# Causal mask added in place in PSUM before a plain maximum, with a new order of the work and early maxima for the first step

### What is the reference?

```python
scores = einsum('bhqd,bhkd->bhqk', qc, k) * scale
scores = where(k_pos > q_pos, -inf, scores)
m = max(scores, axis=-1)
p = softmax(scores - m, axis=-1)
oc = einsum('bhqk,bhkd->bhqd', p, v)
```

### Which lines change?

The mask becomes a 128x128 float32 square. On a diagonal job VectorE adds it in place to the last 128 columns of both heads in one operation, waits for that, and takes the maximum of both heads with the operation that the other jobs use. In the planner the estimated cost of a diagonal job and four parameters of the order are changed. The first step's maxima are turned right after they are made, and the stores of the second block's queries and keys (`send`) come behind the first step's maxima on SyncE's queue.

```diff
-LEAD = (12000, 11000, 8000, 8000)
-PATIENCE = 100
+LEAD = (12000, 8000, 10000, 6000)
+PATIENCE = 200
 HOLD = 20
-EAGER = 4
-LATENCY = 450
+EAGER = 6
+LATENCY = 500
...
-            slots[m % 2] = clock["vector"] = max(clock["vector"], clock["tensor"] + LATENCY) + 2.08 * w + 64 + 64 * (c == B)
+            slots[m % 2] = clock["vector"] = max(clock["vector"], clock["tensor"] + LATENCY) + 2.08 * w + 64 + 420 * (c == B)
...
     plan, tail = make_plan(NB, G)
+
+    plan.remove(("maxrows", 0))
+    plan.insert(plan.index(("maxima", 0)) + 1, ("maxrows", 0))
...
-        mask_qk = sb("mask_qk", [P, BLK], BF16)
+        mask_qk = sb("mask_qk", [P, P], F32)
...
             stack_q(0, slice(2, PAIRS), q_stacked[0])
             stack_k(0, slice(2, PAIRS), k_stacked[0])
-            send(0, 1)
-            send(1, 1)
             for it in plan:
...
                     if s == 0:
+                        send(0, 1)
+                        send(1, 1)
                         stack_q(1, slice(0, PAIRS), q_stacked[1])
                         stack_k(1, slice(0, PAIRS), k_stacked[1])
...
-            pool.affine_select(out=mask_qk[:, BLK - P:BLK], in_=mask_qk[:, BLK - P:BLK], compare_op=ALU.is_ge, fill=MASKED,
+            pool.affine_select(out=mask_qk[:, :], in_=mask_qk[:, :], compare_op=ALU.is_ge, fill=MASKED,
                                base=0, pattern=[[-1, P]], channel_multiplier=1).then_inc(pool_step, 1)
...
                     dve.wait_ge(scores_ready, m + 1)
-                    if c < B:
-                        dve.tensor_reduce(out=part_max[:, s % 2, t, 2 * hp:2 * hp + 2, c], in_=score_ps[:, m % 2, :, 0:w],
-                                          axis=AX.X, op=ALU.max).then_inc(scores_read, 1)
-                    else:
+                    if c == B:
                         if m == 0:
                             dve.wait_ge(pool_step, 4)
-                        for i in range(2):
-                            here = score_ps[:, m % 2, i, 0:w]
-                            last = dve.tensor_tensor_reduce(out=here, in0=here, in1=mask_qk[:, BLK - w:BLK], scale=1.0, scalar=LOWEST,
-                                                            op0=ALU.add, op1=ALU.max,
-                                                            accum_out=part_max[:, s % 2, t, 2 * hp + i:2 * hp + i + 1, c])
-                        last.then_inc(scores_read, 1)
+                        square = score_ps[:, m % 2, :, w - P:w]
+                        dve.tensor_tensor(square, square, mask_qk[:, :].rearrange("p (a k) -> p a k", a=1).to_broadcast([P, 2, P]),
+                                          ALU.add).then_inc(scores_masked, 1)
+                        masked += 1
+                        dve.wait_ge(scores_masked, masked)
+                    dve.tensor_reduce(out=part_max[:, s % 2, t, 2 * hp:2 * hp + 2, c], in_=score_ps[:, m % 2, :, 0:w],
+                                      axis=AX.X, op=ALU.max).then_inc(scores_read, 1)
```

More of the change, by code:

```diff
@@ L18 @@
 MASKED = -1.0e30
-LOWEST = -3.0e38
 LN_EPS = 1e-5
 HALVES = 2
-LEAD = (12000, 11000, 8000, 8000)
-PATIENCE = 100
+LEAD = (12000, 8000, 10000, 6000)
+PATIENCE = 200
 HOLD = 20
-EAGER = 4
-LATENCY = 450
+EAGER = 6
+LATENCY = 500
 SPLIT_MAXIMA = 1600
@@ L477, in block_kernel @@
         scores_ready = sem("scores_ready")
+        scores_masked = sem("scores_masked")
         scores_read = sem("scores_read")
@@ L949, in _ @@
             dve.memset(q_stack[:, 0, :, :].bitcast(F32), 0.0).then_inc(q_filled, 1)
+            masked = 0
             for it in plan:
```

### What does the profiler show before the change?

One profiled execution on the slowest core, in us unless ns is written; L12 is line 12 of the kernel. 1 busy time (PEld: TensorE's weight loads), 2 busy tenths in 40 slices (PEclk: granted clock), 3 DMA queues, 4 the chain that ended last, 5 costly groups with the idle time before them and its releaser, 6 DMA issues.

```text
span 596.8 us, 10274 instructions
## 1 busy us (share of the span) xinstructions
PE 524.4 (88%) x3241; PEld 242.6 (41%) x3241; DVE 463.1 (78%) x1125; ACT 351.7 (59%) x803; POOL 141.4 (24%) x218
## 2 busy tenths in 40 slices
PE   5457889999999998999999999999998999998880
PEld 3233444444444444443333433444434335664460
DVE  3666699989999987988899998988963525767683
ACT  3014566565666664667677776776787984331450
POOL 9801120212011101020101001002013157224744
PEclk9757699999999998999999999999999999999995
DMA  6637000471101281100000000000001012221223
GB/s 153 145 107 117 3 1 2 110 135 29 29 1 29 59 141 45 29 2 29 2 0 29 2 0 29 1 1 2 2 1 38 19 34 57 45 56 34 44 68 92
DMA packets 21749, 25.70 MB, mean 43 GB/s; under 512 B 2993, under 2 KB 18105, under 8 KB 21177
## 3 DMA queue, kind: packets, MB, share of 16 engines
q1 hardware_dynamic: 19728, 21.77, 16.0%
q0 software_dynamic: 1536, 3.15, 2.9%
q10 hardware_dynamic: 432, 0.13, 0.1%
HBM read 16.39 MB, written 8.26 MB: 41 GB/s over the span
## 4 chain that ended last, share of the span: by engine, by line
PE 59%; DVE 12%; DMA 9%; ACT 7%; issue 5%; SPq 3%; POOL 3%; POOLq 0%; ACTq 0%; DVEq 0%
PE out_ps L1293 20%; PE ring_ps L1276 16%; PE score_ps L1255 10%; ACT probs L857 6%; DMA q_stack<-max_rows 5%; DVE part_max L979 4%; DVE score_ps L986 3%; PE score_ps L1382 3%; DMA k_stack<-parts_dram 2%; SPq L600 1%; PE ring_ps L1399 1%; PE ring_ps L1302 1%; PE ring_ps L1263 1%; POOL after_k L802 1%; PE score_ps L1334 1%
## 5 line engine op out<-in xcount | busy, mean ns | idle before, releaser
L857 ACT ACTIVATE probs<-ring_ps 128x512 f32<-128x512 f32 (+3 forms) x611 | 280.5, 541 | 129.2 <-PE ring_ps L1276 127.8
L979 DVE TENSOR_REDUCE part_max<-score_ps 128x2 f32<-128x1024 f32 x192 | 227.3, 1221 | 28.8 <-PE score_ps L1255 27.4
L1276 PE MATMUL ring_ps<-q_stack,k_stack 64*128 64x512 f32 (+3 forms) x611 | 184.3, 425 | 20.7 <-ACT probs L857 12.2
L1255 PE MATMUL score_ps<-k_stack,q_stack 64*128 64x512 f32 (+3 forms) x640 | 154.1, 435 | 19.9 <-DMA k_stack<-parts_dram 10.1
L1293 PE MATMUL out_ps<-probs,v_aug 128*32 128x512 f32 (+3 forms) x1280 | 153.8, 553 | 2.4 <-POOL probs L728 2.1
L1276 PEld LDWEIGHTS ring_ps<-q_stack,k_stack 64*128 64x128 f32 x611 | 89.1, 190 | 125.6 <-ACT probs L857 102.7
L986 DVE CUSTOM_DVE_ANT_0 score_ps<-score_ps,mask_qk 128x128 f32<-128x128 f32 (+3 forms) x256 | 118.9, 519 | 22.6 <-PE score_ps L1255 22.0
L1255 PEld LDWEIGHTS score_ps<-k_stack,q_stack 64*128 64x128 f32 x640 | 74.3, 195 | 91.1 <-DVE part_max L986 30.8
L728 POOL TENSOR_SCALAR_AFFINE_SELECT probs<-probs 128x512 f32<-128x512 f32 x64 | 40.6, 634 | 170.5 <-ACT probs L857 170.3
L1293 PEld LDWEIGHTS out_ps<-probs,v_aug 128*32 128x32 f32 x1280 | 25.5, 109 | 38.5 <-issue 17.5
L789 POOL DMA_INDIRECT qk_parts<-xs_dram,after_q x30 | 30.8, 1025 | 25.7 <-DVE after_q L1118 17.9
(11 more groups left out here) (175 smaller groups left out, 402.9 us busy)
## 6 DMA issues: line engine op xcount, KB each, us to landing
parts_dram<-qk_parts SPq DMA_DIRECT2D x16, 256.0 KB, 3.5
q_stack<-parts_dram SPq DMA_DIRECT2D x12, 256.0 KB
k_stack<-parts_dram SPq DMA_DIRECT2D x6, 512.0 KB, 14.2
sorted_dram<-after_q SPq DMA_DIRECT2D x30, 64.0 KB, 1.5
x_sb<-in_L_attn_x_dram SPq DMA_DIRECT2D x4, 256.0 KB, 5.7
q_stack<-max_rows SPq DMA_DIRECT2D x64, 4.0 KB
w_gu<-n_L_ffn_expert_gate_dram SPq DMA_DIRECT2D x8, 128.0 KB, 2.1
w_gu<-in_L_ffn_expert_up_dram SPq DMA_DIRECT2D x8, 128.0 KB, 2.4
```

The lines of the kernel that those rows point to most:

```text
L857: act.activation(probs[:, n % RING, 0:w], bank(it)[:, 0:w], ACT.Exp, scale=SCALE).then_inc(probs_ready, 1)
L979: dve.tensor_reduce(out=part_max[:, s % 2, t, 2 * hp:2 * hp + 2, c], in_=score_ps[:, m % 2, :, 0:w], axis=AX.X, op=ALU.max).then_inc(score ...
L1255: last = mm(score_ps[:, m % 2, i, 0:w], q_stack[rows, B % 2, 2 * g + hp, t * P:(t + 1) * P], k_stack[rows, c, 2 * g + hp, 0:w], start=True ...
L1276: mm(bank(it)[:, 0:w], k_stack[rows, j // TPB, u, j % TPB * P:(j % TPB + 1) * P], q_stack[rows, B % 2, u, skip:BLK], start=True, stop=True ...
```

### What were the times without the change?

| what | before |
|---|---|
| time, median of 3 (lowest to highest) | 602.2 us (598.51 to 602.86) |
| the profiled execution: time, span | 599.0 us, 596.8 us |
| TensorE matmul (PE) busy | 524.4 us, 88% of the span |
| VectorE (DVE) busy | 463.1 us, 78% |
| ScalarE (ACT) busy | 351.7 us, 59% |
| mean granted TensorE clock, as a share of full speed | 0.947 |
| chain that ended last, by engine | PE 59%, DVE 12%, DMA 9%, ACT 7% |

### What did the forecast say?

The prediction took TensorE and VectorE, both nearly full in the attention stage, as the bound, with VectorE's return of buffers deciding. It summed 602.2 + 11 - 2 to about 611 us, range 598 to 624.

### What happened to the run time?

The edit cost 2.4% of the run time.

| what | before | after |
|---|---|---|
| time, median of 10 runs each (lowest to highest) | 600.1 us (594.31 to 602.86) | 613.83 us (609.79 to 618.34) |
| ratio, 95% interval | | 1.0238 (1.0193 to 1.0284) |
| the profiled execution: time, span | 599.0, 596.8 us | 617.4, 615.2 us |
| VectorE busy | 463.1 us | 493.2 us |
| mean granted TensorE clock of the profiled execution | 0.947 | 0.922 |

The change makes the kernel slower by 2.4%. Every ratio in this document compares fast runs alone; two runs were slow, one of the order alone at 614.54 us, which the median given for that kernel includes, and one of the kernel before at 604.7 us. The profiled execution is one of the longer ones, so its 18.4 us of added span overstate the 13.7 us between the medians.

A forecast was written before the change was run, and what follows sets the result against it.

The forecast's parts named there:

- Each masked job gets 0.35 us longer, 45 us in all: On VectorE, a full-width masked job goes from 1.30 to about 1.65 us; 128 such jobs add some 45 us.
- 8 to 14 us of that reach the end: Of VectorE's 45 us extra work, 8 to 14 us lengthen the path; idle room and the plan's lead absorb the rest.
- TensorE's work stays what it was, so what counts is whether VectorE can hand back buffers as fast: In the attention stage, TensorE's work is unchanged; VectorE's speed in returning score buffers and maxima decides; no size of its own.
- The early maxima gain 1 to 3 us: At the start, turning the first step's maxima without their wait of almost 7 us gains 1 to 3 us overall.
- The sum, 611 us: Whole kernel: 602.2 us plus 11 for VectorE's extra work, minus 2 for the early start, about 611 us.
- The operation's term: The 11 us in the sum for VectorE's longer masked jobs, from the 8 to 14 us put on the path.

The follow-up runs named there:

- the order alone: The changed kernel with the fused mask operation put back, keeping the new planner values, early maxima and later stores: 612.05 us, ratio 1.0143.
- the operation alone: The kernel before with only the mask's operation exchanged for addition in place, then plain maximum; order, planner and start unchanged: 610.3 us, ratio 1.0154.

### Why the prediction came out in size, and where its reasons were short

The loss of 2.38% has two main causes, each of which costs some 1.5% by itself. The mask in two operations, on the old order, costs 1.54% (0.84 to 2.24): 610.3 us. The planner's new values, with the fused mask and the old start, cost 1.56% (0.83 to 2.28): 610.75 us. The new start alone changes the time by -0.39% (-0.77 to -0.02). All three together give 613.83 us, 2.38% slower (1.93 to 2.84). The single effects add up to 2.71%; within the intervals that is the same, so whether the two losses add or partly overlap isn't shown.

- *Each masked job gets 0.35 us longer, 45 us in all.* The mechanism was right and the size a little high. Full-width jobs follow each other every 1.60 us in place of 1.30, and the narrower ones also take 0.30 us more: 128 x 0.30 = 38 us. VectorE's busy time rose by 30.1 us; of the other 8 us, the pause of 0.04 us between addition and maximum explains 5, and the rest is open.
- *8 to 14 us of that reach the end.* Right for the operation by itself: 1.54% of 601.8 us is 9.3 us (5 to 13 by the interval). VectorE's share of the chain that ended last rose from 12% to 35% there. On top of the new order its price is less certain: with the fused operation put back into the changed kernel the ratio to the kernel before was 1.0143 (1.0028 to 1.0258), against 1.0238 with the new operation, and the two intervals overlap. With the addition left out of the changed kernel it ran in 608.14 us, so there the addition costs some 6 us (1 to 13 by the intervals) for 49.6 us of VectorE work. A second addition, 52.0 us more, costs 41.3 us, of which up to 20 us, by an estimate from the mean granted clocks (0.907 against 0.935), may be TensorE's lower clock.
- *TensorE's work stays what it was, so what counts is whether VectorE can hand back buffers as fast.* This step failed. It left the planner's values out of the sum, as if an order had no price. With these values alone the kernel took 610.75 us, 1.56% or some 9 us more, with VectorE's busy time unchanged (462.8 against 463.1 us). TensorE and VectorE wait more for each other there: VectorE for scores 57.2 us instead of 38.7, TensorE's weight loads for VectorE 59.4 us instead of 47.4. How the order does this is open. In the planner's own estimate the new values charge 1549 ns for a full-width masked job, close to the 1600 ns of the new operation and far from the 1300 ns of the old one; yet the new operation is no faster on the order planned for it (613.83 us) than on the old one (610.3 us).
- *The early maxima gain 1 to 3 us.* Right by themselves: the start alone is 0.39% faster, some 2 us and barely clear of the noise, and in its trace the second step's exponentials can start at 58.88 us, 1.9 us earlier than before. In the whole change the trace shows no gain by 61 us: TensorE turns the first step's maxima 4.2 us earlier, but the second step's exponentials can start only at 60.92 us, 60.77 before. That step's maxima still queue behind the loads of the second block's stacked queries and keys, issued until 44.8 us in both. The stores that feed these loads now stand behind the first step's maxima, and its longer masked jobs delay them by 2.0 us (36.39 us, against 34.36 with the start alone). So the two parts of the change work against each other here.
- *The sum, 611 us.* That 613.83 us is near it is partly luck. The forecast was 9 us more than 602.2, a median of three that lies 2.1 us above that of all ten, and 13.7 us were measured. A loss of some 9 us, as large as the one that was counted, was missing. The operation's term was 11 us where 9.3 was measured, the three effects together came to some 2 us less than their sum, within the noise, and the starting point was high.

TensorE's clock may be part of it. Between 84 and 96 us the changed kernel's TensorE waited 3.0 us for VectorE's maxima; then its clock stood at 1.2 GHz from 96 to 108 us, and it did 50 matmuls where the kernel before did 70. The Trainium skill ("TensorE: Matmul & The Clock Gate", section "A second HAM failure mode: psum-queue depth-cycling") describes, for another kernel, frequent short idle gaps between groups of matmuls, from cycling through PSUM buffers, as a way in which the clock falls back; this trace agrees as far as one such fall, with half the clock for 12 us behind such waits, and no run shows that they caused it. With the addition left out of the changed kernel TensorE stood idle for 2.29 of the same 12 us (3.22 in the changed kernel), and its clock stayed at 1.00 until 108 us. With the planner's values alone the mean clock of the timed runs was 0.933, against 0.941 for the kernel before; with the operation alone it was 0.940, as before. As an estimate from these clocks and the spans, the planner's values bring some 11 us more at half clock, worth up to about half of their loss. But with the addition left out of the changed kernel, the new order was still 1.22% slower at a mean clock of 0.940, so a lower clock isn't the whole price of the order.

### What carries over to other kernels?

Where two engines hand buffers back and forth and both are nearly full, an issue order has a price of its own: measure a new order with the old operations, and the new operation on the old order, before reading anything into both together. Cost the operation by the spacing of its instances in the trace, not by the duration of one, and ask how much slack the order leaves: here the same addition cost some 6 us the first time and 41.3 us the second, the second partly, it may be, through a lower TensorE clock.

### What did the hardware show that was not expected?

A few waits of at most 1.0 us each, with TensorE still busy for 8.78 of 12 us, stood ahead of a full 12 us at half clock, all of them shown as busy. That the waits brought the fall is not shown: with the addition left out, TensorE was busy for 9.71 of the same 12 us and kept its clock. Such a stretch is invisible in the busy share (100%) and plain in the count of matmuls (50 against 70) and in the granted clock (0.50).
